# Router's second layer in fp32, tokens as rows, from one Gelu pass; half 0's choice of experts ahead of half 1's transposes

## What was changed

The Gelu output of each router step is kept once, in fp32, in one of four buffers. `logits(n)` takes 128 tokens of it as the stationary tile and rW2 in fp32 as 4 moving columns, four times for a half, so that logits come out with tokens as rows. The second Gelu pass, the remainders, the copy by ScalarE and the transposes of logits are gone. TensorE does `logits(2)`, `logits(3)` ahead of `transpose_xn(3)`, and half 0's counting products ahead of `router(4)`; VectorE does `choose(0)`, `count_up(0)` ahead of `xT_low(3)`. The semaphore of the stores of h is split into three.

```diff
 # ScalarE
-                for dst in (rh_raw[n % 3], rh_hi[n % 3]):
-                    ins = nc.scalar.activation(dst[:, :], bank[RB[n % 3]][:, :], ACT.Gelu,
-                                               bias=vec[:, V_RB1 + rc:V_RB1 + rc + 1])
-                ins.then_inc(rh_hi_ok, 1)
+                if n >= RC:
+                    act.wait_ge(rh_used, n - RC + 1)
+                nc.scalar.activation(rh[rc][:, :], bank[RB[n % 3]][:, :], ACT.Gelu,
+                                     bias=vec[:, V_RB1 + rc:V_RB1 + rc + 1]).then_inc(rh_ok, 1)
...
             router(2)
+            router(3)
             xT_high(3)
-            router(3)
             w2e_high(1, 1)
-            act.wait_ge(rh_used, RC)
-            nc.scalar.activation(logitsT[0][0:2 * E, :], bank[0][0:2 * E, :], ACT.Copy).then_inc(logitsT_ok, 1)
...
 # GpSimd
             w2e_low(1, 0)
-            rh_low(5)
-            rh_low(6)
-            rh_low(7)
...
 # VectorE
-                dve.wait_ge(logits_done, k + 1)
-                parts = bank[(6, 2)[k]][:, 0:G * 2 * E].rearrange("p (g e) -> p g e", e=2 * E)[:, s]
-                then(V.tensor_tensor(lg[:, s, :], parts[:, :, 0:E], lead(rb2_bc[:, :], n), ALU.add))
-                then(V.tensor_tensor(lg[:, s, :], parts[:, :, E:2 * E], lg[:, s, :], ALU.add))
+                dve.wait_ge(rh_used, RC * (k + 1))
+                raw = bank[2 * k][:, 0:n * E].rearrange("p (g e) -> p g e", e=E)
+                then(V.tensor_tensor(lg[:, s, :], raw, lead(rb2_bc[:, :], n), ALU.add))
...
-            normalise(3, lambda: (rh_low(0), rh_low(1)))
-            rh_low(2)
-            xT_low(3)
-            rh_low(3)
+            normalise(3)
             choose(0)
             count_up(0, mask_a_ok)
-            rh_low(4)
+            xT_low(3)
             first_positions()
 # TensorE
-                T.matmul(bank[2 * k][0:2 * E, :], rw2_st[:, rc, :], rh_hi[n % 3][:, :], start=rc == 0, stop=False)
-                T.matmul(bank[2 * k][0:2 * E, :], rw2_st[:, rc, :], rh_lo[n % 3][:, :], start=False,
-                         stop=rc == RC - 1).then_inc(rh_used, 1)
+                pe.wait_ge(rh_ok, n + 1)
+                for g in range(GH):
+                    ins = T.matmul(bank[2 * k][:, g * E:(g + 1) * E], rh[rc][:, rows(g)],
+                                   vec[:, V_RW2 + rc * E:V_RW2 + (rc + 1) * E], start=rc == 0 and g == 0,
+                                   stop=rc == RC - 1 and g == GH - 1)
+                ins.then_inc(rh_used, 1)
...
             logits(1)
+            logits(2)
+            logits(3)
             transpose_xn(3)
-            logits(2)
-            router(4)
-            logits(3)
-            router(5, lambda: turn_logits(0))
-            router(6)
-
             pe.wait_ge(mask_a_ok, 1)
             ... # half 0's counting products
+            router(4)
+            router(5)
+            logits(4)
+            router(6)
+            logits(5)
             router(7)
-            logits(4)
+            logits(6)
             keep_warm(8, 3)
 
             for a in range(2 * GH):
                 pe.wait_ge(onehot_a_ok, a // GH + 1)
                 ins = T.matmul(bank[0][:, 0:NAP], ohlo_a[:, a, :], tabrhs_a[:, a, :], start=a == 0, stop=a == 2 * GH - 1)
             ins.then_inc(table_a_done, 1)
-            logits(5)
-            logits(6)
             logits(7)
-            turn_logits(1)
             keep_warm(8, 3)
```

More of the change, by code:

```diff
@@ L77, in tower @@
     powers = place("powers", [DC, SEQ], 207.25)
[L79 to L83, removed]
+    rh = [place(f"rh{i}", [HT], 160.75 + 2 * i) for i in range(RC)]
     be1_bc = place("be1_bc", [E, HID], 128)
@@ L203, in tower @@
     c_done, attn_ok, attnT_done, h2_ok = sem("c_done"), sem("attn_ok"), sem("attnT_done"), sem("h2_ok")
-    router_done, rh_hi_ok, rh_ok = sem("router_done"), sem("rh_hi_ok"), sem("rh_ok")
-    rh_pool_ok, rh_used, logitsT_ok, logits_done = sem("rh_pool_ok"), sem("rh_used"), sem("logitsT_ok"), sem("logits_done")
+    router_done, rh_ok, rh_used = sem("router_done"), sem("rh_ok"), sem("rh_used")
     shifted_ok, exp_ok, mask_ok, counts_done = sem("shifted_ok"), sem("exp_ok"), sem("mask_ok"), sem("counts_done")
@@ L210, in tower @@
     onehot_ok, table_done, emap_ok, idx_ok = sem("onehot_ok"), sem("table_done"), sem("emap_ok"), sem("idx_ok")
-    xn_stored, h2_stored, zero_ok = [sem("xn_stored0"), sem("xn_stored1")], sem("h2_stored"), sem("zero_ok")
+    xn_stored, h2_stored = [sem("xn_stored0"), sem("xn_stored1")], [sem("h2_stored0"), sem("h2_stored1")]
+    zero_ok, zero_stored = sem("zero_ok"), sem("zero_stored")
     gathered = [sem("gathered0"), sem("gathered1")]
@@ L261, in _ @@
             sp.wait_ge(zero_ok, 1)
-            sp.dma_start(out[TOKENS:TOKENS + P, :], zero[:, :]).then_inc(h2_stored, 16)
+            sp.dma_start(out[TOKENS:TOKENS + P, :], zero[:, :]).then_inc(zero_stored, 16)
             for k in range(2):
@@ L265, in _ @@
                 sp.wait_ge(h2_ok, 2 * (k + 1))
-                sp.dma_start(out[half(k), :].rearrange("(g p) n -> p g n", p=P), h[:, gs, :]).then_inc(h2_stored, 16)
+                sp.dma_start(out[half(k), :].rearrange("(g p) n -> p g n", p=P), h[:, gs, :]).then_inc(h2_stored[k], 16)
                 sp.wait_ge(xn_v_ok, 4 + 2 * (k + 1))
@@ L295, in w2e_low @@
                 ins.then_inc(w2e_ok, 1)
[L297 to L304, removed]
             pool.wait_ge(cst_in, 32)
             inverse_deviation(0)
-            pool.wait_ge(wsm_hi_ok, 6)
+            pool.wait_ge(wsm_hi_ok, 5)
             for c in range(DC):
@@ L363, in _ @@
             pool.wait_ge(xn_stored[1], 16)
-            pool.wait_ge(h2_stored, 48)
+            pool.wait_ge(zero_stored, 16)
+            for k in range(2):
+                pool.wait_ge(h2_stored[k], 16)
             for j in range(NT):
@@ L464, in _ @@
             hi_part(cw_hi[:, :], cw_raw[:, :], wsm_hi_ok)
-            hi_part(rw2_st[:, :, 0:E], vec[:, V_RW2:V_RW2 + RC * E].rearrange("p (c e) -> p c e", e=E), wsm_hi_ok)
             hi_part(rw1_hi[:, :, :], rw1_raw[:, :, :], wsm_hi_ok)
@@ L512, in _ @@
             w2e_high(3, 1)
-            act.wait_ge(rh_used, 2 * RC)
-            nc.scalar.activation(logitsT[1][0:2 * E, :], bank[2][0:2 * E, :], ACT.Copy).then_inc(logitsT_ok, 1)
             table(3, ACT.Exp)
@@ L517, in _ @@
             nc.scalar.activation(ex[:, :, :], lg[:, :, :], ACT.Exp).then_inc(exp_ok, 1)
-            act.wait_ge(h2_stored, 48)
+            for k in range(2):
+                act.wait_ge(h2_stored[k], 16)
             def xg_high(j, par):
@@ L667, in residual @@
                 dve.wait_ge(h2_ok, 2 * (k + 1))
-            def rh_low(n):
-                dve.wait_ge(rh_hi_ok, n + 1)
-                lo_part(rh_lo[n % 3][:, :], rh_raw[n % 3][:, :], rh_hi[n % 3][:, :], rh_ok)
             for k in range(KC):
@@ L694, in _ @@
             normalise(0)
-            dve.wait_ge(wsm_hi_ok, 5)
-            lo_part(rw2_st[:, :, E:2 * E], vec[:, V_RW2:V_RW2 + RC * E].rearrange("p (c e) -> p c e", e=E),
-                    rw2_st[:, :, 0:E], wsm_ok)
+            dve.wait_ge(wsm_hi_ok, 4)
             lo_part(bw_st[:, :, S:2 * S], bw_raw[:, :, :], bw_st[:, :, 0:S], wsm_ok)
@@ L800, in first_slots @@
                                 ALU.mult)
-                dve.wait_ge(h2_stored, 32)
+                dve.wait_ge(h2_stored[0], 16)
                 for a in range(2):
@@ L1094, in logits, with router @@
                 k, rc = divmod(n, RC)
[L1095 to L1098, removed]
-                T.matmul(bank[2 * k][0:2 * E, :], rw2_st[:, rc, :], rh_hi[n % 3][:, :], start=rc == 0, stop=False)
-                T.matmul(bank[2 * k][0:2 * E, :], rw2_st[:, rc, :], rh_lo[n % 3][:, :], start=False,
-                         stop=rc == RC - 1).then_inc(rh_used, 1)
-            def router(n, between=None):
+                pe.wait_ge(rh_ok, n + 1)
[4 more added lines that the diff above has]
+                ins.then_inc(rh_used, 1)
+            def router(n):
                 k, rc = divmod(n, RC)
@@ L1107, in router @@
                 if n >= 3:
-                    pe.wait_ge(rh_hi_ok, n - 2)
+                    pe.wait_ge(rh_ok, n - 2)
                 o = slice(rc * P, (rc + 1) * P)
@@ L1113, in router @@
                     T.matmul(dst, rw1_lo[:, c, o], xT_hi[:, c, half(k)], start=False, stop=False)
-                if between:
-                    between()
                 pe.wait_ge(xT_ok, 2 * DC + DC * (k + 1))
@@ L1119, in router @@
                 ins.then_inc(router_done, 1)
[L1121 to L1128, removed]
             pe.wait_ge(zero_ok, 1)
@@ L1144, in _ @@
             second_layer(1)
-            pe.wait_ge(wsm_ok, 5)
+            pe.wait_ge(wsm_ok, 4)
             b_proj(0)
```

## What the kernel has to compute

```python
h = tok(x); h = h + attn(layernorm(h))
xi = layernorm(h)                                     # 1024 tokens x 256
rh = gelu(xi @ rW1 + rb1, approximate=False)          # 1024 x 512
router_logits = rh @ rW2 + rb2                        # 1024 x 4
router_probs = softmax(router_logits)
expert_weights, expert_indices = top_k(router_probs, 2)
# each expert e: gelu(xi @ We1[e] + be1[e]) @ We2[e] + be2[e], weighted, summed over the two experts
```

## Baseline

| | |
|---|---|
| median of 3 runs | 239.79 us (239.14 to 240.95) |
| profiled execution, own time | 238.27 us |
| its span | 236.5 us |
| mean granted TensorE clock | 0.977 |
| TensorE matmul, weight load | 207.6 us (88%), 172.1 us (73%) |
| VectorE, ScalarE, GpSimd busy | 155.2, 119.7, 109.4 us |

### One profiled run, no edit

How to read it: one execution, slowest core, us unless ns; L and a number is a source line. 1 busy time by engine, 2 the same in 40 slices (tenths; PEclk the granted TensorE clock), 3 DMA queues, 4 the chain that set the end, 5 groups by cost and what they waited for, 6 DMA issues and landing times.

```text
span 236.5 us, 4527 instructions
## 1 busy us (share of the span) xinstructions
PE 207.6 (88%) x1252; PEld 172.1 (73%) x1257; DVE 155.2 (66%) x337; ACT 119.7 (51%) x215; POOL 109.4 (46%) x114
## 2 busy tenths in 40 slices
PE   8999989596689657999999999999999999999910
PEld 3788576373556323878999999999999999999910
DVE  2787788989986999998765545455545555555300
ACT  4896568388578566052363334545543345444500
POOL 0000638989499949914176333344442323222250
PEclk9999999799999999999999999999999999999985
DMA  6999999322481001000043132222220222222122
GB/s 178 354 335 395 406 360 350 111 91 89 177 305 51 0 3 46 22 22 25 0 69 52 38 44 44 44 44 42 29 35 26 44 44 44 22 22 25 22 22 22
DMA packets 15868, 24.00 MB, mean 101 GB/s; under 512 B 1809, under 2 KB 12049, under 8 KB 15729
## 3 DMA queue, kind: packets, MB, share of 16 engines
q1 hardware_dynamic: 12064, 18.86, 23.2%
q0 software_dynamic: 3648, 4.98, 13.6%
q10 hardware_dynamic: 144, 0.01, 0.0%
HBM read 19.13 MB, written 4.72 MB: 101 GB/s over the span
## 4 chain that ended last, share of the span: by engine, by line
PE 60%; DVE 25%; DMA 5%; issue 3%; ACT 2%; POOL 2%; SPq 1%; DVEq 0%; POOLq 0%
PE bank L1008 14%; PE bank L1009 14%; PE bank L1010 14%; PE bank L1245 6%; DMA out_rows<-y_w,scatter_idx 3%; DVE scan_out L646 2%; DVE xn L619 2%; DVE stats L606 2%; DMA w_raw<-in_w 2%; PE bank L1028 2%; PE bank L1029 2%; PE bank L1217 1%; PE bank L1023 1%; DVE gate L655 1%; DVE hpre L936 1%
## 5 line engine op out<-in xcount | busy, mean ns | idle before, releaser
L370 POOL DMA_INDIRECT out_rows<-y_w,scatter_idx x19 | 30.3, 1593 | 65.3 <-ACT y_w L540 57.1
L1008 PE MATMUL bank<-w2e_hi,hT_hi 128*128 x152 | 44.5, 293 | 0.0
L936 DVE TENSOR_TENSOR hpre<-bank,be_bc 128x512 f32<-128x512 f32 x38 | 26.0, 691 | 26.7 <-PE bank L1010 24.8
L1010 PE MATMUL bank<-w2e_hi,hT_lo 128*128 x152 | 43.0, 283 | 0.0
L1009 PE MATMUL bank<-w2e_lo,hT_hi 128*128 x152 | 43.0, 283 | 0.0
L581 DVE TENSOR_TENSOR hT_lo<-hT_raw,hT_hi 128x512 fp32r<-128x512 f32 x38 | 26.1, 692 | 15.5 <-ACT hT_hi L533 15.4
L1008 PE MATMUL bank<-w1e_hi,xg_hi 128*128 x76 | 30.4, 400 | 1.5 <-DVE xg_lo L581 1.5
L1009 PE MATMUL bank<-w1e_lo,xg_hi 128*128 x76 | 29.8, 392 | 0.0
L1010 PE MATMUL bank<-w1e_hi,xg_lo 128*128 x76 | 29.7, 391 | 0.0
L287 POOL TENSOR_TENSOR w1e_lo<-w1e_raw,w1e_hi 128x256 fp32r<-128x256 f32 x32 | 27.6, 899 | 4.5 <-ACT w1e_hi L379 4.5
L1009 PEld LDWEIGHTS bank<-w2e_lo,hT_hi 128*128 128x128 f32 x152 | 29.1, 192 | 0.0
(11 more groups left out here) (210 smaller groups left out, 423.0 us busy)
## 6 DMA issues: line engine op xcount, KB each, us to landing
w1e_raw<-in_we SPq DMA_DIRECT2D x4, 1024.0 KB, 12.6
w2e_raw<-in_we SPq DMA_DIRECT2D x4, 1024.0 KB, 11.9
x_raw<-in_xT SPq DMA_DIRECT2D x12, 256.0 KB, 4.9
be_bc<-in_be SPq DMA_DIRECT2D x1, 2048.0 KB, 8.5
out_rows<-h SPq DMA_DIRECT2D x2, 512.0 KB, 5.2
xn_rows<-xn SPq DMA_DIRECT2D x2, 512.0 KB, 3.1
w_raw<-in_w SPq DMA_DIRECT2D x6, 128.0 KB, 4.4
rw_raw<-in_rw SPq DMA_DIRECT2D x1, 512.0 KB, 6.6
```

Source lines behind the costliest of these rows:

```text
L370: nc.gpsimd.indirect_dma_start(out=out[:, :], out_offset=bass.IndirectOffsetOnAxis(ap=scatter_idx[:, j:j + 1], axis=0), in_=y_w[:, j % 2, ...
L936: V.tensor_tensor(hpre[:, par, n * 512:(n + 1) * 512], bank[4 + n][:, :], be1_bc[:, bass.ds(e, 1), n * 512:(n + 1) * 512].squeeze(1), ALU. ...
L1008: T.matmul(dst, st_hi, mv_hi, start=first, stop=False)
L1010: return T.matmul(dst, st_lo, mv_hi, start=False, stop=last)
```

## Forecast, written ahead of the run

The order of work between 62 and 94 us was taken to decide when the expert pipeline starts, with TensorE full behind 109 us. Later table +0.5, clock's fall +1.4, lost addition -0.2 gave +1.7: 241.2 us, range 238.3 to 242.8.

## Measured

| | before | after |
|---|---|---|
| median | 239.46 us (238.05 to 240.95, 4 runs) | 246.67 us (245.87 to 247.97, 4 runs) |
| profiled execution, its span | 238.27, 236.5 us | 245.87, 244.1 us |
| mean granted TensorE clock | 0.977 | 0.951 |
| VectorE, ScalarE, GpSimd busy | 155.2, 119.7, 109.4 us | 152.3, 113.8, 103.2 us |

What follows compares the result with a forecast made beforehand.

Steps and rivals of the forecast that it cites:

- TensorE has three more router steps and two more products of logits between half 0's counting and the first table: TensorE ahead of the first table: four routers, three logits, eight keep-warm matmuls; table at 86.1, 0.5 us later than before.
- The estimate of 0.9 us for the four fp32 products of a step: New logits(n) on TensorE: 0.9 us, estimated from the counting product's two passes in 0.24, against 0.46 for the old.
- Half 1's choice moves with the table and is 0.2 us shorter for one addition less: VectorE behind the first table: two remainders precede choose(1), which moves with the table; one addition less gives 0.2 us back.
- a small saving where GpSimd's work goes away: VectorE ahead of the first table: freed of GpSimd's remainders beside it, it would have the slots at about 81.5.
- An idle stretch of TensorE of 3.2 us lets the clock fall and costs 1.4 us: TensorE from 72.3 to 75.5, no keep-warm: clock falls, 1.4 us more, table at 87.5; taken as likelier than not.
- a loss on the whole: Whole kernel: +1.7 us with the clock's fall, +0.3 without; 0.24 chance of slower by over 1%.

## Looking back

### Why the prediction was wrong

**The cause of the outcome.** The kernel went from 239.5 to 246.7 us chiefly because one VectorE subtraction of two SBUF operands, in half 1's choice of experts, was held for a whole row of eight GpSimd subtractions: 5.99 us, where the same operation took 0.69 us before. It stands on the path to the expert pipeline's first up-projection. TensorE idled 5.41 us for it and went on at half clock for some 3 us. Of the 7.6 us between the two spans, 3.9 are the longer choice, 1.4 the restart at half clock, and 2.3 a choice that started later because the first table was late. With one addition done twice, and GpSimd's row left in place, the subtraction took 0.69 us again, the span was 5.4 us shorter than the changed kernel's, and the kernel took 241.1 us. With GpSimd's eight subtractions moved ahead of the gathers instead, it took 0.17 us and the kernel 240.5 us; this also freed the other operations of the choice from the row.

**TensorE has three more router steps and two more products of logits between half 0's counting and the first table: right.** The forecast had half 0's choice at 71.4 and the first table's product at 87.5 us. They came at 71.49 and 88.05. Finishing the choice 3.4 us sooner gained nothing, since TensorE's program order put that work in front of the table; VectorE idled 7.6 us until the table was there. The estimate of 0.9 us for the four fp32 products of a step was right too: 24 passes took 2.6 us, so a step's eight took 0.87.

**Half 1's choice moves with the table and is 0.2 us shorter for one addition less: this step failed.** It did start with the table, 2.3 us late. But the forecast took its length as fixed, 4.1 us less the lost addition, and it became 8.0; the restart at half clock behind it, 1.4 us, was no term of the sum at all. The trace of before had the warning in it: the 16-element operations of VectorE with two inputs in SBUF took 0.17 us where GpSimd was quiet and 0.65 to 0.75 us where it ran subtractions, so the two engines held each other up. The forecast read this as a small saving where GpSimd's work goes away. It did not ask how half 1's choice would meet the row of eight subtractions that follows GpSimd's second gather. The Trainium skill has this conflict in "SBUF — State Buffer", section "Who interferes with whom": a VectorE instruction with two SBUF inputs contends with a GpSimd instruction that reads SBUF. The traces agree, with 0.17 against 0.69 us for a subtraction of two SBUF inputs, while a reduction, with one input, took 0.27 us in the midst of the row as elsewhere. "SBUF — State Buffer" of the Trainium skill also says, in its section "Summary: rules for kernel authors", that the second of the two to issue blocks until the first finishes. The 0.69 us fit that; the 5.99 us across eight instructions, for a subtraction that started 0.48 us ahead of the first of them, do not, and here the measurement decides.

**Why it struck after and not before.** Shown: a shift of some tenths ends it. The kernel with the first addition of the choice done twice took 241.1 us, and one with a memset of 0.48 us ahead of half 1's choice 243.0 us; in both no operation waited for more than one GpSimd instruction. In the changed kernel and in the one with 14 keep-warm matmuls (products of zeros that only occupy TensorE) in TensorE's idle stretch, whose table came 1.9 us earlier, the same operation started 0.48 us ahead of the row and was held 5.99 us both times, so it is no accident of one execution. Removing an addition from the choice was enough to bring it there. Not settled: what lets an operation in after one instruction in one case and after eight in the other. With the addition done twice, another operation, a multiplication on 128 elements instead of a subtraction on 16, started 0.48 us ahead of the row as well and took 0.74 us. Whether the operation's kind decides, or an instant finer than these starts show, no run isolates.

**An idle stretch of TensorE of 3.2 us lets the clock fall and costs 1.4 us: the size was about right, the cause is doubtful.** TensorE idled 3.6 us there, and the clock was 0.50 from 73.2 to 80 us in the changed kernel; its fall came 0.8 us after TensorE went idle. But with the idle stretch filled by 14 matmuls it fell at 71.2, with TensorE busy without a break, and in the kernel with the memset it fell at 70.8, 1.5 us before TensorE went idle. In the kernel before, TensorE was idle from 77 to 79 us and the clock stayed at 1.00. So the idle stretch was not needed for the fall. What stood in front of it each time was 24 passes of four columns in a row; that they are its cause is not shown. Having the clock back sooner by the 14 matmuls was worth 2.2 us where GpSimd's row had been moved and nothing was held (238.3 against 240.5 us); with the hold in place the two medians differ by 1.0 us (245.7 against 246.7), which is within their spread.

**What of the change was good.** With only the router's second layer changed (fp32 products from one Gelu pass, tokens as rows), and the order of work as before, the kernel took 236.9 us, ratio 0.990 (0.985 to 0.995), or 0.993 when the three slowest of its ten runs are counted in. There the table started at 81.7 us, 3.9 us sooner than before. The forecast put a loss on the whole and had not separated the layer from the order.

### What to carry to other kernels

Where the trace shows short two-input VectorE operations stretched to a GpSimd instruction's length, keep long rows of GpSimd subtractions away from the chain of short VectorE operations that the path goes through. Here GpSimd had 11.8 us idle ahead of the gathers, and with the row there half 1's choice took 1.7 us instead of 4.1 before the change and 8.0 after it. When a change moves a dependent chain, compare it with what each neighbour runs in its new place, and do not carry its old length over. And before putting a choice earlier, count what program order leaves on the other engine between it and its first use.

### What the runs showed of the hardware that was not expected

- A VectorE subtraction with two SBUF operands waited 5.99 us across eight GpSimd subtractions issued back to back, in two kernels, while in four traces with the same row all such operations waited about 0.5 us each. The row itself was shorter with VectorE shut out: 5.48 us against 5.61 to 5.66.
- The start of the held operation, 0.48 us ahead of the row, does not decide by itself: another operation with the same start took 0.74 us.
- The granted clock fell from 1.00 to 0.50 with TensorE busy in every half microsecond, behind or during 24 fp32 passes of four columns (at 71.2 and 70.8 us with transposes following, at 84.3 us while the passes still ran). In these traces a TensorE that was busy all the time did not keep its clock.
